# Second attention: TensorE transposes replaced by transposing DMAs, with two sets of score banks

## The chip, the cores and the metric

One Trainium2 chip, one core. The metric is the time of one execution on the device in microseconds, the median of three runs; lower is better.

## What is computed

x is 4 batches of 1024 rows of 256. The block adds four terms to it, each on a layer norm of the sum so far:

```python
x = x + _L0_xattn_ref(_layernorm(x), ctx, mask, ...)   # one head over 77 keys
x = x + _L0_ffn_ref(_layernorm(x), ...)                # sigmoid gate, squared ReLU
x = x + _L1_xattn_ref(_layernorm(x), ctx, ctx, ...)    # 16 heads of 64, 77 keys each
x = x + _L1_ffn_ref(_layernorm(x), ...)                # int8-like quantised x, weights and hidden
```

The change concerns the third term and the weights of the fourth. In the third, q, k, v come from 256x1024 weights, the scores of 16 heads are softmaxed over the 77 context rows, and the context is multiplied by a 1024x256 matrix. In the fourth, gate, up and down weights (704x256, 704x256, 256x704) are rounded to integers by a scale for each row.

## The kernel before, in words

The rows of x are worked in NT = 32 tiles of 128. Stage 1 (first attention and first feed-forward) also builds, for the second attention, G1 = Wq1 K^T of each batch (256 x 1232: 16 heads by 77 keys) and VW1 = V Wo (1232 keys, padded to NJ = 10 chunks of 128, by 256). Both are kept as a pair of f16 arrays, a high part and the rest, and every product of two such pairs takes three matmuls (high by high, high by low, low by high).

Stage 2, the second attention, is `step3`, written once for each engine. A step s works on several tiles at once: layer norm 3 of tile s+1, the softmax of tile s, the product with VW1 of tile s-1, and residual, layer norm 4 and largest value of tile s-2. `run_steps3` (L406) writes out the first and the last steps and loops over the rest four at a time. Each engine runs its own list in order and waits on semaphores. For one tile:

- PE (L1436): `scores` in three groups of heads (6, 5, 5) of six matmuls and one for the mask, into banks 0, 1, 2; ten f32 transposes (L1460) of the normalised probabilities `attn` into banks 4, 5, 7; two f32 transposes (L1469) of the normalised x; then 30 matmuls of 256 columns into bank 6. All matmuls are recorded at L1312.
- DVE (L1112): for each group of heads the maximum (`largest`, L1128), the subtraction into `es` (`shift`, L1136), the sum (`sums`, L1144), then reciprocals (L1152); the two layer norms (L971, L976, L982, L986), the low part of x (L1195), the residual (L1158) and a maximum over xn4 (L1203).
- ACT (L728): the exponentials (L752), and from the transpose banks an f32 copy (L742) and an f16 copy (L743) of the probabilities.
- POOL (L571): the reciprocal square root of each layer norm (L522, a power), `scale_probs` (L590: es times the reciprocal sums, 847 and 385 columns) and `low` (L582: f32 copy minus f16 copy, in three pieces).

A score bank is written anew when `shift` of the tile before has read it. `es`, `attn`, `aTf` and the f16 pair `aT` exist once.

The weights of the last stage are loaded at the end of stage 1 and quantised at the end of stage 2: `row_scales` (L1091 on) and `integers` (L1102, L1104) on DVE, `round_weights` (L724) on ACT, transposes on PE (L1491) and copies on ACT (L778). Those of w_down come inside stage 3 (`down_weights`, after the third of eight groups of four tiles). Stage 3 transposes its quantised x by a DMA from the SP queue (L487), 128 x 1024 elements of bf16 (256 KB) in each of eight DMAs, and ends with the down product and the stores.

## Time and profile before

| | us |
|---|---|
| median of 3 runs (lowest to highest) | 698.98 (697.71 to 700.29) |
| the profiled execution, its own time | 698.29 |
| its span, first to last instruction | 696.4 |
| granted TensorE clock, mean | 0.949 |
| PE / DVE / POOL / ACT busy | 605.6 / 557.1 / 350.8 / 322.3 |
| share of PE in the chain that ended last | 46% |

The clock is a share of full speed: 1.00 is 2.4 GHz, 0.50 is 1.2 GHz. Stage 1 ends at 290.8 us, stage 2 (32 tiles) runs to 585.9, stage 3 from there to the end. The span is cut by stage to read it, since shares of the whole mix stages with different limits. Matmul durations are modelled; starts are good. A start-to-start distance on one engine tells what an instruction costs there, since a record can overlap the next by some 0.09 us.

### The profile page before, as it was taken

To read this page: it belongs to the slowest core of one execution; us is meant where nothing else is said; L and a number is where in the kernel's file an instruction comes from. 1 tells how busy PE (TensorE), PEld (TensorE's weight loads), DVE (VectorE), ACT (ScalarE), POOL (GpSimd) and SP (SyncE) were. 2 spreads that over 40 slices of the span, in tenths; PEclk is the share of its full clock that TensorE was granted. 3 is DMA by queue.
4 is the path that set the end of the run, shared out by engine and by line. 5 is a ranking of instruction groups with operands and counts; after the bars stand their busy time and mean duration, and the time that the engine had idled before them with its cause. 6 is when DMAs were issued, how large, how long until landed. Compare 5 with 4: busy or idle time off the path is not lost.

```text
span 696.4 us, 14565 instructions
## 1 busy us (share of the span) xinstructions
PE 605.6 (87%) x3912; PEld 441.2 (63%) x3912; DVE 557.1 (80%) x1588; ACT 322.3 (46%) x733; POOL 350.8 (50%) x479
## 2 busy tenths in 40 slices
PE   3775999999999999789999999999999984888485
PEld 2554877877778787456767676767676763232164
DVE  3576887888878887589989998989898987689756
ACT  1222334344343343245545454545454565678693
POOL 2012344343443444157777777777777762356431
PEclk9957999999999999899999999999999996899879
DMA  8900000000000000300000000000000000323098
GB/s 278 336 3 0 2 1 1 0 0 0 0 0 0 0 2 2 125 0 2 2 0 0 0 0 0 0 0 0 0 0 0 0 1 13 72 61 83 0 313 291
DMA packets 27940, 27.67 MB, mean 40 GB/s; under 512 B 11087, under 2 KB 23942, under 8 KB 27910
## 3 DMA queue, kind: packets, MB, share of 16 engines
q1 hardware_dynamic: 23493, 19.00, 9.0%
q0 software_dynamic: 3312, 8.13, 3.4%
q10 hardware_dynamic: 1104, 0.17, 0.1%
q8 instruction: 14, 0.23, 0.1%
q14 instruction: 17, 0.13, 0.1%
HBM read 12.88 MB, written 4.19 MB: 25 GB/s over the span
## 4 chain that ended last, share of the span: by engine, by line
PE 46%; issue 24%; ACT 9%; DVE 9%; POOL 8%; DMA 2%; DVEq 1%; POOLq 0%; SPq 0%; ACTq 0%
PE bank L1312 39%; PE bank L1460 5%; POOL small L522 3%; POOL work L553 2%; ACT work L829 2%; POOL arena L619 2%; DVE small L971 2%; ACT work L793 1%; ACT work L695 1%; DVE work L986 1%; DMA arena<-in_L_xattn_Wo 1%; DMA work<-work 1%; PE bank L1469 1%; ACT work L787 1%; ACT work L685 1%
## 5 line engine op out<-in xcount | busy, mean ns | idle before, releaser
L1312 PE MATMUL bank<-arena,work 128*128 (+3 forms) x1536 | 231.8, 300 | 10.0 <-DVE work L1195 3.7
L1312 PEld LDWEIGHTS bank<-arena,work 128*128 128x128 f16 x1536 | 142.5, 98 | 80.6 <-issue 24.3
L522 POOL TENSOR_TENSOR small<-small 128x1 f32<-128x1 f32 x128 | 70.3, 549 | 196.2 <-DVE small L982 196.2
L1312 PE MATMUL bank<-work 128*128 128x256 f32 (+5 forms) x704 | 136.2, 338 | 11.5 <-POOL work L545 8.6
L1312 PEld LDWEIGHTS bank<-work 128*128 128x128 f32 (+1 forms) x704 | 100.1, 197 | 28.8 <-issue 9.8
L582 POOL TENSOR_TENSOR work<-work 128x384 f16<-128x384 f32 (+1 forms) x96 | 95.7, 996 | 39.4 <-ACT work L743 37.4
L742 ACT ACTIVATE work<-bank 128x384 f32<-128x384 f32 (+1 forms) x96 | 51.5, 537 | 134.2 <-PE bank L1460 134.2
L590 POOL TENSOR_TENSOR work<-work,small 128x847 f32<-128x847 f32 x64 | 76.5, 1217 | 15.8 <-DVE small L1152 15.8
L1128 DVE TENSOR_REDUCE small<-bank 128x5 f32<-128x385 f32 (+1 forms) x96 | 55.9, 583 | 16.0 <-PE bank L1312 16.0
L752 ACT ACTIVATE work<-work,small 128x385 f32<-128x385 f32 (+1 forms) x96 | 64.3, 670 | 6.9 <-DVE work L1136 6.9
L1144 DVE TENSOR_REDUCE small<-work 128x5 f32<-128x385 f32 (+1 forms) x96 | 55.1, 574 | 5.3 <-ACT work L752 4.9
L1136 DVE TENSOR_TENSOR work<-bank,small 128x385 f32<-128x385 f32 (+1 forms) x96 | 55.9, 582 | 2.1
L971 DVE BATCH_NORM_STATS2 small<-x_sb 128x6 f32 (+1 forms) x128 | 53.5, 418 | 1.9 <-ACT arena L655 0.4
L743 ACT ACTIVATE work<-bank 128x384 f16<-128x384 f32 (+1 forms) x96 | 52.0, 541 | 0.0
L986 DVE TENSOR_SCALAR work<-x_sb,small 128x256 f32 (+1 forms) x96 | 45.7, 476 | 6.8 <-POOL small L522 2.9
L1312 PE MATMUL bank<-work,arena 128*128 128x154 f32 (+3 forms) x272 | 47.7, 302 | 0.6 <-ACT work L655 0.6
L619 POOL TENSOR_TENSOR arena<-work 128x512 f32<-128x512 f32 x24 | 30.2, 1269 | 30.7 <-ACT work L793 30.7
L1040 DVE SCALAR_TENSOR_TENSOR arena<-bank,small,arena 128x308 f32 (+1 forms) x32 | 17.2, 539 | 31.6 <-ACT arena L704 31.6
L1460 PE MATMUL bank<-ident,work 128*128 128x128 f32 x320 | 40.5, 274 | 2.0 <-POOL work L590 2.0
L1312 PEld LDWEIGHTS bank<-work,arena 128*128 128x128 f32 x272 | 40.4, 201 | 2.8 <-issue 1.2
L681 ACT ACTIVATE work<-bank 128x256 f32<-128x256 f32 x32 | 12.3, 384 | 63.0 <-PE bank L1312 63.0
L787 ACT ACTIVATE work<-bank,small 128x512 f32<-128x512 f32 x48 | 31.9, 688 | 18.7 <-PE bank L1312 9.4
(172 smaller groups left out, 1011.1 us busy)
## 6 DMA issues: line engine op xcount, KB each, us to landing
work<-work POOLq DMA_DIRECT2D x16, 384.0 KB, 4.4
x_sb<-in_x SPq DMA_DIRECT2D x4, 1024.0 KB, 12.4
out_x<-x_sb SPq DMA_DIRECT2D x8, 512.0 KB, 4.8
work<-work POOLq DMA_DIRECT2D x7, 256.0 KB, 2.3
arena<-in_L_xattn_Wk SPq DMA_DIRECT2D x1, 1024.0 KB, 10.2
arena<-in_L_xattn_Wq SPq DMA_DIRECT2D x1, 1024.0 KB, 12.0
xn<-in_L_xattn_Wv SPq DMA_DIRECT2D x1, 1024.0 KB, 6.0
xn<-in_L_xattn_Wo SPq DMA_DIRECT2D x1, 1024.0 KB, 9.1
```

Of the source, the lines that this page charges most:

```text
L522: nc.gpsimd.tensor_tensor(rs, ve, neghalf, ALU.pow).then_inc(n[tag + "_rstd"], 1)
L582: nc.gpsimd.tensor_tensor(aT[1][:, a:b_, :].rearrange("p j t -> p (j t)"), aTf[:, a * P:b_ * P], aT[0][:, a:b_, :].rearrange("p j t -> p ( ...
L590: nc.gpsimd.tensor_tensor(attn[:, h0 * L:(h0 + nh) * L].rearrange("p (h k) -> p h k", h=nh), es[:, h0 * L:(h0 + nh) * L].rearrange("p (h k ...
L743: nc.scalar.activation(aT[0][:, a:b_, :].rearrange("p j t -> p (j t)"), src, ACT.Copy, scale=PROB_SCALE)\
L752: nc.scalar.activation(part, part, ACT.Exp, scale=unscale[:, 0:1]).then_inc(n["exp3_done"], 1)
L971: v.bn_stats(st, tile(i)).then_inc(n[tag + "_stats"], 1)
L986: v.tensor_scalar(dst, tile(i), mv[:, 0:1], rs, ALU.subtract, ALU.mult).then_inc(n[ready], 1)
L1128: v.tensor_reduce(mx3[:, h0:h0 + nh], banks[q][:, 0:nh * L].rearrange("p (h k) -> p h k", h=nh), AX.X, ALU.max).then_inc(n["max3_ready"], 1)
L1136: v.tensor_tensor(es[:, h0 * L:(h0 + nh) * L].rearrange("p (h k) -> p h k", h=nh), banks[q][:, 0:nh * L].rearrange("p (h k) -> p h k", h=n ...
L1144: v.tensor_reduce(sum3[:, h0:h0 + nh], es[:, h0 * L:(h0 + nh) * L] .rearrange("p (h k) -> p h k", h=nh), AX.X, ALU.add).then_inc(n["sum3_r ...
L1312: return nc.tensor.matmul(o_, l, r, start=start, stop=stop)
L1460: last = nc.tensor.transpose(banks[ABANK[q]][:, (jj - a) * P:(jj - a + 1) * P], attn[:, jj * P:(jj + 1) * P], ident[:, :])
```

## The change

**Transposes.** The twelve TensorE transposes of a tile go. POOL scales `es` in place, ACT writes the f16 high part into `P16` (`high`), POOL the low part beside it (`low`), and one DMA from the SP queue transposes both parts, 128 x 2560 elements of f16 (640 KB), into `aT`. The normalised x goes the same way through `x16` (128 x 512, 128 KB) into `xT3`. A step waits for the DMA's semaphore before its 30 matmuls.

**Buffers and order.** `es`, `P16`, `aT`, `xT3` exist twice; the scores use banks 0 to 2 and 3 to 5 in turn, the product banks 6 and 7. The pipeline is longer: at step s, layer norm 3 is of tile s+2, the softmax of s, scaling and splitting of s-1, the product of s-2, the tail of s-3. All steps are written out; there is no loop.

**Layer norms.** ACT normalises both (x times rs plus nm); POOL makes nm after each power. DVE loses two normalisations, the low part of x and one reciprocal, and gains a scaling of the sums.

**Weights.** Row scales move to steps 3, 5, 7 (DVE), rounding to int8 to steps 4, 6, 8 (ACT), a widening DMA from POOL to steps 5, 7, 9, a transposing DMA to steps 6, 8, 10 (SP). `down_weights` and the transposes at the end of stage 2 go; two small matmuls for the down scales stay.

The diff, cut to what the prediction speaks of; its parts are, in order: buffers, the order of steps, SP, POOL (four parts), ACT (two), DVE (six), PE (four) and DVE in stage 3's weights.

```diff
 used[0] = 0
+es = [wk(KEYS) for _ in range(2)]
+P16 = [wk(NJ * P).bitcast(F16).rearrange("p (l k) -> p l k", l=2) for _ in range(2)]
+aT = [wk(NJ * P).bitcast(F16).rearrange("p (j t) -> p j t", t=P) for _ in range(2)]
 xn3 = wk(D)
-xT3 = [wk(D // 2).bitcast(F16).rearrange("p (c t) -> p c t", c=NC) for _ in range(2)]
-es = wk(KEYS)
-attn = wk(NJ * P)
-aTf = wk(NJ * P)
-aT = [wk(NJ * P // 2).bitcast(F16).rearrange("p (j t) -> p j t", j=NJ) for _ in range(2)]
-gb = wk(NI * D // 2).bitcast(BF16).rearrange("p (m n) -> p m n", m=NI)
-ub = wk(NI * D // 2).bitcast(BF16).rearrange("p (m n) -> p m n", m=NI)
+x16 = wk(D).bitcast(F16).rearrange("p (l c) -> p l c", l=2)
+xT3 = [wk(D).bitcast(F16).rearrange("p (j t) -> p j t", t=P) for _ in range(2)]
...
-def run_steps3(eng, step):
-    for s in range(-1, 3):
-        step(s, True, s >= 0, s >= 1, s >= 2)
-    with eng.Fori(0, (NT - 4) // UNROLL) as g:
-        for r in range(UNROLL):
-            step(g * UNROLL + (3 + r), True, True, True, True)
-    for s in range(NT - 1, NT + 2):
-        step(s, False, s < NT, s < NT + 1, True)
+FIRST3, LAST3 = -2, NT + 3
+def steps3(step):
+    for s in range(FIRST3, LAST3 + 1):
+        step(s, 0 <= s + 2 < NT, 0 <= s < NT, 0 <= s - 1 < NT, 0 <= s - 2 < NT, 0 <= s - 3 < NT)
...
+        def transpose_probs():
+            sp.wait_ge(n["P16_ready"], 2 * i + 2)
+            wait(sp, n["attn3_out"], i - 1)
+            sp.dma_start_transpose(aT[i % 2][:, :, :], P16[i % 2].rearrange("p l k -> p (l k)"))\
+                .then_inc(landed("aT_ready", i)[0], 16)
+        def transpose_x():
+            sp.wait_ge(n["x16_ready"], s + 3)
+            wait(sp, n["scores3_done"], 3 * (s + 1))
+            sp.dma_start_transpose(xT3[s % 2][:, :, :], x16.rearrange("p l c -> p (l c)"))\
+                .then_inc(landed("xT3_ready", s + 2)[0], 16)
+        if ln3:
+            transpose_x()
+        if probs:
+            transpose_probs()
+        k = (s - 6) // 2
+        if s % 2 == 0 and 0 <= k < 3:
+            sp.wait_ge(n0[f"w_widened_{k}"], 16)
+            sp.dma_start_transpose((wgT, wuT, wdT)[k].rearrange("p a n -> p (a n)")
+                                   .rearrange("p (a n) -> p a n", n=P), wb[k])\
+                .then_inc(n0[f"w_transposed_{k}"], 16)
+    steps3(step3)
...
+        def scale_probs(e):
+            h0, nh = HALVES[e]
+            pool.wait_ge(n["rec3_ready"], i + 1)
+            part = es[i % 2][:, h0 * L:(h0 + nh) * L].rearrange("p (h k) -> p h k", h=nh)
+            nc.gpsimd.tensor_tensor(part, part, rec3[:, h0:h0 + nh].unsqueeze(2).to_broadcast([P, nh, L]),
+                                    ALU.mult).then_inc(n["probs3_ready"], 1)
+        def low(e):
+            h0, nh = HALVES[e]
+            cols_ = slice(h0 * L, (h0 + nh) * L)
+            pool.wait_ge(n["P16_high"], 2 * i + e + 1)
+            if i >= 2:
+                pool.wait_ge(*landed("aT_ready", i - 2))
+            nc.gpsimd.tensor_tensor(P16[i % 2][:, 1, cols_], es[i % 2][:, cols_], P16[i % 2][:, 0, cols_],
+                                    ALU.subtract).then_inc(n["P16_ready"], 1)
...
+            pool.wait_ge(n["ln3_var_eps"], s + 3)
+            wait(pool, n["xn3_ready"], s + 2)
+            nc.gpsimd.tensor_tensor(rs3, ve3, neghalf, ALU.pow).then_inc(n["ln3_rstd"], 1)
+            pool.wait_ge(n["ln3_rstd"], s + 3)
+            nc.gpsimd.tensor_scalar(nm3, mv3[:, 0:1], rs3, -1.0, ALU.mult, ALU.mult).then_inc(n["ln3_shift"], 1)
...
+        if probs:
+            scale_probs(0)
+            scale_probs(1)
+        if tail:
+            pool.wait_ge(n["ln4_var_eps"], j + 1)
+            wait(pool, n["xn4_ready"], j)
+            nc.gpsimd.tensor_tensor(rs4, ve4, neghalf, ALU.pow).then_inc(n["ln4_rstd"], 1)
+            pool.wait_ge(n["ln4_rstd"], j + 1)
+            nc.gpsimd.tensor_scalar(nm4, mv4[:, 0:1], rs4, -1.0, ALU.mult, ALU.mult).then_inc(n["ln4_shift"], 1)
+        if probs:
             low(0)
             low(1)
...
+        if ln3:
+            pool.wait_ge(n["x16_high"], s + 3)
+            nc.gpsimd.tensor_tensor(x16[:, 1, :], xn3, x16[:, 0, :], ALU.subtract).then_inc(n["x16_ready"], 1)
+        k = (s - 5) // 2
+        if s % 2 == 1 and 0 <= k < 3:
+            pool.wait_ge(n0["w_integers"], k + 1)
+            nc.gpsimd.dma_start(wb[k], wq8[k]).then_inc(n0[f"w_widened_{k}"], 16)
+    steps3(step3)
...
+        def high(e):
+            h0, nh = HALVES[e]
+            cols_ = slice(h0 * L, (h0 + nh) * L)
+            act.wait_ge(n["probs3_ready"], 2 * i + e + 1)
+            if i >= 2:
+                act.wait_ge(*landed("aT_ready", i - 2))
+            nc.scalar.activation(P16[i % 2][:, 0, cols_], es[i % 2][:, cols_], ACT.Copy).then_inc(n["P16_high"], 1)
+        if ln3:
+            act.wait_ge(n["ln3_shift"], s + 3)
+            wait(act, n["x16_ready"], s + 2)
+            nc.scalar.activation(xn3, tile(s + 2), ACT.Identity, scale=rs3, bias=nm3).then_inc(n["xn3_ready"], 1)
+            act.wait_ge(n["xn3_ready"], s + 3)
+            if s >= -1:
+                act.wait_ge(*landed("xT3_ready", s + 1))
+            nc.scalar.activation(x16[:, 0, :], xn3, ACT.Copy).then_inc(n["x16_high"], 1)
         if soft:
             exps(0)
-        if prod:
-            high(2)
+        if probs:
+            high(0)
         if soft:
...
+        if probs:
+            high(1)
+        if tail:
+            act.wait_ge(n["ln4_shift"], j + 1)
+            if j == LATE:
+                for k in range(3):
+                    act.wait_ge(n0[f"w_transposed_{k}"], 16)
+            nc.scalar.activation(xn4[:, j, :], tile(j), ACT.Identity, scale=rs4, bias=nm4).then_inc(n["xn4_ready"], 1)
         if soft:
             exps(2)
+        if s in (4, 6, 8):
+            integer_weights((s - 4) // 2)
...
+        if s == 3:
             dve.wait_ge(n0["w_ffn1_loaded"], 80)
-            dve.wait_ge(n0["w_rows_zeroed"], 2)
-            row_scales(0)
-        if isinstance(s, int) and s == NT:
-            integers(0)
-            row_scales(1)
-        if isinstance(s, int) and s == NT + 1:
-            integers(1)
+            dve.wait_ge(wz, 2)
+        if s in (3, 5, 7):
+            row_scales((s - 3) // 2)
+        if s == 9:
+            spread_scales()
...
+            if s >= 2:
+                dve.wait_ge(n["P16_ready"], 2 * (s - 2) + (q + 2) // 2)
...
+        def reciprocals():
+            dve.wait_ge(n["sum3_ready"], 3 * s + 3)
+            v.tensor_scalar(sum3s, sum3, 1.0 / PROB_SCALE, None, ALU.mult).then_inc(n["sum3_scaled"], 1)
+            wait(dve, n["probs3_ready"], 2 * s)
+            dve.wait_ge(n["sum3_scaled"], s + 1)
+            v.reciprocal(rec3, sum3s).then_inc(n["rec3_ready"], 1)
         if ln3:
-            stats(n, "ln3", s + 1, st3)
+            stats(n, "ln3", s + 2, st3)
         if tail:
-            dve.wait_ge(n["attn3_out"], i + 1)
-            v.scalar_tensor_tensor(tile(i), banks[6][:, 0:D], unscale[:, 1:2], tile(i), ALU.mult, ALU.add)\
+            dve.wait_ge(n["attn3_out"], j + 1)
+            v.scalar_tensor_tensor(tile(j), banks[6 + j % 2][:, 0:D], unscale[:, 1:2], tile(j), ALU.mult, ALU.add)\
                 .then_inc(n["x_after_attn3"], 1)
         if ln3:
-            moments(n, "ln3", s + 1, st3, mv3)
+            wait(dve, n["ln3_shift"], s + 2)
+            moments(n, "ln3", s + 2, st3, mv3)
...
-            add_eps(n, "ln3", s + 1, mv3, ve3)
+            dve.wait_ge(n["ln3_moments"], s + 3)
+            v.tensor_scalar(ve3, mv3[:, 1:2], EPS, XN_SCALE ** -2, ALU.add, ALU.mult).then_inc(n["ln3_var_eps"], 1)
...
+            dve.wait_ge(n["xn4_ready"], j + 1)
+            v.tensor_reduce(amax[:, j:j + 1], xn4[:, j, :], AX.X, ALU.max,
+                            apply_absolute_value=True).then_inc(n["absmax_ready"], 1)
         if soft:
             sums(2)
-            reciprocals(1)
-        if tail:
-            dve.wait_ge(n["xn4_ready"], i + 1)
-            v.tensor_reduce(amax[:, bass.ds(i, 1)], xn4[:, i, :], AX.X, ALU.max,
-                            apply_absolute_value=True).then_inc(n["absmax_ready"], 1)
+            reciprocals()
...
+            wait(pe, n["scores3_shifted"], 3 * (s - 2) + q + 1)
+            o_ = banks[3 * (s % 2) + q][:, 0:nh * L]
+            for l, r in ((0, 0), (0, 1), (1, 0)):
+                for c in range(NC):
+                    mm(o_, xT3[s % 2][:, l * NC + c, :], G1[r][:, batch(s), c, h0 * L:(h0 + nh) * L],
                        c == 0 and l + r == 0, False)
...
+            wait(pe, n["x_after_attn3"], i - 1)
+            pe.wait_ge(*landed("aT_ready", i))
+            o_ = banks[6 + i % 2][:, 0:D]
+            for jj in range(NJ):
+                for r in range(2):
+                    mm(o_, aT[i % 2][:, jj, :], VW1[r][:, batch(i), jj, :], jj + r == 0, False)
+            for jj in range(NJ):
+                last = mm(o_, aT[i % 2][:, NJ + jj, :], VW1[0][:, batch(i), jj, :], False, jj == NJ - 1)
             last.then_inc(n["attn3_out"], 1)
...
-    for u in range(2 * NC):
-        pe.wait_ge(n0["w_quantised"], u // NC + 1)
-        for m in range(NI):
-            last = nc.tensor.transpose(banks[u][:, :].bitcast(BF16)[:, m * P:(m + 1) * P],
...
-            nc.tensor.transpose(view[0:IR, D + c * P:D + (c + 1) * P], db[:, c, full * P:I], identb[:, :])
-        for c in range(NC):
-            last = mm(banks[0][:, D + c * P:D + (c + 1) * P], sdB[:, c, :], ident[:, :], True, True)
-        last.then_inc(n0["w_down_transposed"], 1)
+    pe.wait_ge(n0["sd_spread"], NC)
...
     share_max(n["xmax_spread"], n["xmax_steps"])
-    for g in range(DOWN_AT):
+    for k in range(2):
```

Three places show the new order. PE, one step of tile s near the start, written-out steps: before (the numbers are tiles' sizes; L1460 transposes `attn`, L1469 the normalised x):

```order
L1312 MATMUL bank<-arena,work 128x462 [waits scores3_shifted,xT3_ready]
L1312 MATMUL bank<-arena,work 128x462 x5
L1312 MATMUL bank<-mask,ones 128x462
L1312 MATMUL bank<-arena,work 128x385 [waits scores3_shifted]
L1312 MATMUL bank<-arena,work 128x385 x5
L1312 MATMUL bank<-mask,ones 128x385
L1460 MATMUL bank<-ident,work 128x128 [waits aT_high,attn3_normalised]
L1460 MATMUL bank<-ident,work 128x128 x2
```

and now, product and then the next scores (`aT_ready_0` and `xT3_ready_1` are raised by DMAs):

```order
L1333 MATMUL bank6<-arena,work 128x256 [waits aT_ready_0,x_after_attn3]
L1333 MATMUL bank6<-arena,work 128x256 x29
L1333 MATMUL bank3<-arena,work 128x462 [waits scores3_shifted,xT3_ready_1]
L1333 MATMUL bank3<-arena,work 128x462 x5
L1333 MATMUL bank3<-mask3,ones3 128x462
L1333 MATMUL bank4<-arena,work 128x385 [waits scores3_shifted]
```

The transposes between the groups are gone, and the scores of the next tile stand behind a product that waits for a DMA.

POOL, one step, before:

```order
L522 TENSOR_TENSOR small<-small 128x1 [waits xn3_ready,ln3_var_eps]
L582 TENSOR_TENSOR work<-work 128x384 [waits aT_high,attn3_out]
L582 TENSOR_TENSOR work<-work 128x512 [waits aT_high,attn3_out]
L522 TENSOR_TENSOR small<-small 128x1 [waits ln4_var_eps]
L582 TENSOR_TENSOR work<-work 128x384 [waits aT_high,attn3_out]
L590 TENSOR_TENSOR work<-work,small 128x847 [waits rec3_ready,attn3_transposed]
L590 TENSOR_TENSOR work<-work,small 128x385 [waits rec3_ready,attn3_transposed]
```

and now:

```order
L624 TENSOR_TENSOR small<-small 128x1 [waits xn3_ready,ln3_var_eps]
L626 TENSOR_SCALAR small<-small 128x1 [waits ln3_rstd]
L609 TENSOR_TENSOR work<-work,small 128x847 [waits rec3_ready]
L609 TENSOR_TENSOR work<-work,small 128x385 [waits rec3_ready]
L633 TENSOR_TENSOR small<-small 128x1 [waits xn4_ready,ln4_var_eps]
L635 TENSOR_SCALAR small<-small 128x1 [waits ln4_rstd]
L618 TENSOR_TENSOR work<-work 128x847 [waits aT_ready_1,P16_high]
L618 TENSOR_TENSOR work<-work 128x385 [waits aT_ready_1,P16_high]
L641 TENSOR_TENSOR work<-work 128x256 [waits x16_high]
```

The scaling and the low part of one tile now stand in the same step, with both powers and both shifts ahead of the low part and the low part of x behind it.

SP, in the steady steps, two DMAs for each tile (none before):

```order
L498 DMA_TRANSPOSE work<-work 128x4x128 [waits scores3_done,x16_ready]
L492 DMA_TRANSPOSE work<-work 128x20x128 [waits attn3_out,P16_ready]
L498 DMA_TRANSPOSE work<-work 128x4x128 [waits scores3_done,x16_ready]
L492 DMA_TRANSPOSE work<-work 128x20x128 [waits attn3_out,P16_ready]
L498 DMA_TRANSPOSE work<-work 128x4x128 [waits scores3_done,x16_ready]
```

The DMA of the probabilities stands behind that of x, whose `x16_ready` is POOL's last instruction of the step.

## Rows read from the trace of the kernel before

**Rows 1.** The page, part 1: busy us, share of the span, instructions.

```profile
PE 605.6 (87%) x3912; PEld 441.2 (63%) x3912; DVE 557.1 (80%) x1588; ACT 322.3 (46%) x733; POOL 350.8 (50%) x479
```

**Rows 2.** Windows: us; busy PE, PEld, DVE, ACT, POOL; clock; DMA share; GB/s.

```profile
290.80:562.90 272.10, 265.89 (x1915) 186.29 (x1916) 244.30 (x671) 135.70 (x304) 193.33 (x211) 0.99 0.00 1
562.90:585.90 23.00, 16.28 (x124) 11.93 (x122) 18.90 (x40) 14.59 (x31) 11.15 (x13) 0.85 0.00 1
```

**Rows 3.** Timeline of one step and its predecessor: start, us, engine, line, tiles, count.

```profile
440.75 0.36 PE L1312 MATMUL bank<-mask,ones 128*128 x1
...
448.70 0.42 DVE L971 BATCH_NORM_STATS2 small<-x_sb 128x6 f32 x1
...
449.41 0.36 PE L1312 MATMUL bank<-mask,ones 128*128 x1
...
449.61 1.14 PE L1312 MATMUL bank<-arena,work 128*128 x6
...
449.81 0.64 DVE L1128 TENSOR_REDUCE small<-bank 128x6 f32<-128x462 f32 x1 [0.22 <-PE bank L1312]
...
450.37 0.14 DVE L982 TENSOR_SCALAR small<-small 128x1 f32<-128x1 f32 x1
...
450.59 0.55 POOL L522 TENSOR_TENSOR small<-small 128x1 f32<-128x1 f32 x1 [0.74 <-DVE small L982]
...
450.75 1.25 PE L1460 MATMUL bank<-ident,work 128*128 128x128 f32 x10
...
452.99 0.38 PE L1469 MATMUL bank<-ident,work 128*128 128x128 f32 x2
...
453.40 3.67 PE L1312 MATMUL bank<-arena,work 128*128 x30
```

**Rows 4.** Groups of instructions by shape: busy us, mean ns, idle before.

```profile
L522 POOL TENSOR_TENSOR small<-small 128x1 f32<-128x1 f32 x128 | 70.3, 549 | 196.2 <-DVE small L982 196.2
...
L537 POOL COPY work<-work 128x2 f32<-128x2 f32 x28 | 7.0, 251 | 0.0
...
L590 POOL TENSOR_TENSOR work<-work,small 128x847 f32<-128x847 f32 x32 | 51.3, 1603 | 15.8 <-DVE small L1152 15.8
...
L590 POOL TENSOR_TENSOR work<-work,small 128x385 f32<-128x385 f32 x32 | 26.6, 831 | 0.0
...
L582 POOL TENSOR_TENSOR work<-work 128x384 f16<-128x384 f32 x64 | 58.6, 916 | 37.4 <-ACT work L743 37.4
...
L582 POOL TENSOR_TENSOR work<-work 128x512 f16<-128x512 f32 x32 | 37.1, 1158 | 2.1
...
L553 POOL TENSOR_TENSOR work<-work 128x256 f32<-128x256 f32 x32 | 19.6, 612 | 5.1 <-ACT work L695 4.9
...
L752 ACT ACTIVATE work<-work,small 128x385 f32<-128x385 f32 x64 | 41.9, 655 | 2.1 <-DVE work L1136 2.1
...
L724 ACT ACTIVATE arena<-arena,small 128x256 f32<-128x256 f32 x12 | 5.0, 494 | 0.8 <-DVE small L1097 0.8
```

**Rows 5.** The 256 KB transposing DMAs: issue on SP, landing; window of one.

```profile
L487 SPq DMA_TRANSPOSE work<-work x8: 1232/1232/1769, 589.6 to 641.1; - x8
...
DMA to landing us min/median/max: 3.1/3.1/3.3
...
594.60:596.00 1.40, 1.40 (x5) 0.56 (x4) 1.14 (x2) 0.44 (x2) 0.00 (x0) 0.50 1.00 187
```

**Rows 6.** Windows with an idle TensorE, and what the clock did next.

```profile
612.10:614.30 2.20, 0.00 (x0) 0.00 (x0) 2.17 (x6) 1.14 (x2) 0.92 (x1) 1.00 0.27 47
...
615.10:618.50 3.40, 3.40 (x15) 1.56 (x13) 3.40 (x7) 2.40 (x4) 1.85 (x2) 0.50 0.25 80
...
296.60:299.30 2.70, 0.02 (x2) 0.01 (x1) 2.67 (x8) 1.50 (x3) 0.26 (x1) 1.00 0.00 0
...
299.30:303.00 3.70, 3.70 (x25) 2.58 (x26) 3.10 (x9) 0.66 (x2) 2.67 (x3) 1.00 0.00 0
```

**Rows 7.** Timeline, the last steps of the second attention, DVE.

```profile
574.60 1.75 DVE L1091 TENSOR_REDUCE su<-arena 128x6 f32<-128x1536 f32 x1
```

296 lines of the change are left out of this document (96 added, 200 removed).

## The prediction

> **What bounds the kernel now.** I read first the page's part 1, to see that no engine is the obvious limit: PE is busy 87% of the span and DVE 80% [rows 1]. These are averages over three stages, so the windows come next, cut at the ends of the stages. In the 272.1 us of the second attention's 32 regular steps PE is busy 265.9, DVE 244.3, POOL 193.3 and ACT 135.7, the clock at 0.99 [rows 2]. The reader should see that PE is full (98%) and DVE nearly (90%), POOL at 71%. The timeline of a step tells what PE is full of: the mask matmul that opens a step starts at 440.75 and again at 449.41, so a tile takes 8.66 us [rows 3]. The ten transposes take 1.25 us and the two of x about 0.22 in starts, 1.36 with their edges; the 30 product matmuls take 3.67 [rows 3]. Without transposes PE would need 8.66 - 1.36 = 7.3 us a tile. That is the gain on offer: 1.36 us for each of 32 tiles, 43 us. Groups, the transposing DMAs of stage 3, and the clock after an idle PE supply the prices below [rows 4 to 6].
>
> **What the engines do now for a tile.** PE: 7.3 us. DVE: 244.3 / 31.4 tiles = 7.8 busy; two normalisations and the low part of x go (they cost some 0.3 us each in starts), a reciprocal is swapped for a small scaling; about 6.9. POOL gains. Its two powers cost 0.549 each [rows 4]. The two shifts, one column each, are new; the nearest row is the copy of two columns, 0.251 (the power is the other end, 0.549). Scaling stays, 1.603 + 0.831. The low part comes in pieces of 847 and 385 columns: the rows for 384 and 512 columns give 0.916 and 1.158, so 1.9 ns a column, hence 1.79 and 0.92. The low part of x, 256 columns, is 0.65 (0.612 for 256 columns of f32, 0.67 by the f16 line) [rows 4]. Sum: 1.10 + 0.50 + 2.43 + 2.71 + 0.65 = 7.39, plus 0.09 twice where a shift waits for its own power: 7.57 us. ACT loses six copies and gains two normalisations (0.49 by the 256-column row), the f16 part of x and two f16 copies; it stays near 5 us. So no engine has more than 7.6 us of work a tile. By busy time alone the change would win 1 us a tile.
>
> **But the order makes a loop, and the loop is longer.** Follow the critical places in the order. At step s DVE cannot take the maximum of the first scores before PE has made them; PE makes them behind the product of tile s-3; that product waits for a DMA that was issued at step s-2, after POOL's last instruction of that step; and POOL's step could not begin before DVE's variance of step s-2, which stands right behind its score maximum. So from one maximum to that of two steps later everything below happens in a row, and nothing of it overlaps:
>
> 1. DVE, maximum and variance, from 449.81 to 450.51: 0.70 [rows 3].
> 2. POOL, its whole step: 7.57.
> 3. SP issues the DMA of x. Eight blocks of 128 columns took 1.232 us to issue [rows 5]; four by half: 0.62.
> 4. SP issues the DMA of the probabilities, 20 blocks. If an issue has one price, 1.23; if it goes by blocks, 3.08. The transfer in the trace begins as its issue ends, which speaks for counting both, but not for either price. I take 1.8, and keep both ends.
> 5. The transfer: 256 KB took 1.40 us at 187 GB/s [rows 5]; 640 KB by 2.5: 3.50. The 128 KB of x run beside the second issue.
> 6. Landing: 3.1 - 1.23 - 1.40 = 0.47 [rows 5].
> 7. PE, 30 matmuls of the product: 3.67; mask and six matmuls of the first scores, from 449.41 to 450.75: 1.34 [rows 3].
> 8. Four handoffs at 0.09 (450.51 to 450.59 is one): 0.36.
>
> The sum is 20.0 us for two tiles, **10.0 a tile**, against 8.66. With the low issue it is 9.7, with the high one 10.65. A tile is not slower than now only if the loop is below 17.3 us. The second set of score banks does not help, since the scores stand behind the product in PE's queue. DVE's and POOL's buffers are double, but their work for one tile is spread so that each hands over at the end of a step. Of the other new waits, ACT's on the DMA of x (ahead of its exponentials) and POOL's on `aT` of two tiles before are met about when they are asked: x was issued a step earlier, and its 128 KB land some 2.5 us after that (0.62 + 0.7 + 0.47 and handoffs), while POOL's next shift, for which ACT waits anyway, comes 2 us into the step.
>
> **The clock.** PE then works 14.6 us in two steps and is idle 5.4. The idle time does not spread: one of the two steps is paced by the chain inside a step (about 8 us, see the first rival), so the other carries most of it, some 4.5 us in one piece. In the trace PE was idle for 2.2 us from 612.1 and the clock then stood at 0.50, 1.2 GHz, from 615.1 to 618.5; after 2.7 idle us from 296.6, with full work before, it stayed at 1.00, 2.4 GHz [rows 6]. A gap of 4.5 us is longer than both, so I expect the clock to fall in most pairs of steps. A low stretch of 3.4 us costs up to 1.7 of PE's work, which lies in item 7 of the loop, 0.85 a tile; part of it falls into the idle time itself, so I take 0.6: **10.6 a tile**.
>
> **The rest.** Filling and draining: the first scores now need ACT's normalisation, POOL and a DMA (0.49 + 0.4 + 0.65 + 1.23 + 0.7 + 0.47 = 3.9 us where two transposes, a copy and the low part took about 1), and the last product waits for low parts, issue, transfer and landing, 2.7 + 1.8 + 3.5 + 0.5 = 8.5, where 2.65 us passed from the transposes to the product (450.75 to 453.40) [rows 3]. That is +9. Taking the weights out of the last three steps (23.0 us for steps with PE busy 16.3 [rows 2], two reductions of 1.75 [rows 7] among what DVE does there) gives back 4; the same reductions at steps 3, 5 and 7 cost 2 after what DVE's waits hide, and if DVE did not wait they would cost all of 5. ACT's rounding and the three transposing DMAs lie in time that ACT and SP spend waiting; if the loop were not the limit they would still be hidden on ACT. In stage 3, w_down's transposes and their stall go: 2.2 idle us and half of 3.4 slow ones [rows 6], 4 us back. Together +9 - 4 + 2 - 4 = +3. Stage 1 and the end are untouched. That the loops are written out is worth nothing in the sum: PE's issue is not what it waits for, at 98% busy.
>
> **Sum.** 29 steps are paced by the loop (32 less the filling). 29 x (10.6 - 8.66) = 56.3. The profiled execution took 698.3; 698.3 + 56.3 + 3 = 757.6, and the median of the runs stands 0.7 above that execution: **758 us**, 8.5% slower.
>
> A rule on the transfer: for 655,360 bytes the row gives 3.50 us. The Trainium skill (DMA: Bandwidth & Descriptors, Latency and other measured facts) gives DMA transposes 261 GB/s with a non-contiguous middle dimension, 350 to 400 if contiguous. By 261 the transfer is an estimated 2.5 us, a tile 0.5 less and the sum 743; the trace's 187 GB/s lies below either.
>
> **Rivals.**
>
> *The DMA path is short enough, and a step's own chain paces it (faster).* It decides once items 2 to 7 lose 3.6 us, so that the loop is under 16.4. Then a step goes from DVE's first statistics to its variance (448.70 to 450.51, 1.81), POOL's power, shift, scaling, power, shift (4.29), ACT's normalisation and last exponential (0.49 + 0.66 + 0.18), and DVE's last sum, scaling and reciprocal (1.08): 8.5, less 0.3 for overlapping records, 8.2. 29 x (8.2 - 8.66) = -13; 698.3 - 13 + 4 = 689. For it: POOL's spans are rough, and the issue may overlap its transfer. Against: the shortest values in the rows still sum to 19.5. A loop of 17.3 would give no change.
>
> *The loop holds and the clock does not fall.* 10.0 a tile: 698.3 + 39 + 3 = 741; with the low issue 732. For it: the second pair of rows 6. Against: the longer gap here.
>
> *Issue goes by blocks.* 10.65, and 0.85 for the clock, since the gap grows: 11.5 a tile, 698.3 + 82 + 3 = 784. For it: a transposing DMA is 1.23 us on SP for only eight blocks. Against: nothing in the trace has another size.
>
> *The change does not do what it says.* The order shows no transposes left on PE in the second attention, so this has no chance of its own.
>
> **How the numbers follow.** The forecast 0.45; loop without the clock 0.24; issue by blocks 0.12; faster rival 0.14; about no change 0.03; slower still by something unseen 0.02. From no change the measurement can tell 0.5%, 3.5 us. The first, second, third and last are slower: 0.83. Faster 0.14, the same 0.03. The range runs from 718, which takes in the loop without the clock with all its terms at their low ends (725) and a little of the way towards no change, to 788, just over the third rival: it leaves out the faster rival, no change, and the last.
>
> **What the profile would show.** Right: PE idle before the first matmul of the product, released by DMA, 4 us or more in every second step and little in the other; steps of DVE alternating, some 8 and 12 to 13 us; DVE waiting for PE at the residual or at the first maximum; product groups longer than 3.67 us where the clock is 0.5; POOL busy 7.4 us a tile; a landing of 5 to 7 us for 640 KB. Wrong: steps of 8.2 with PE released by DVE (first rival), or a clock of 1.00 throughout (second). If POOL's low part takes clearly less than 1.8 + 0.9, or the 640 KB land in 4 us, the loop shrinks by as much, and each microsecond is worth 14.5 us in the end.

## The result, and the profile after

The changed kernel takes 759.14 us (median of 4 runs, 758.73 to 762.00), the kernel before 698.88 beside it: ratio 1.0873, 95% interval 1.0844 to 1.0901. The profiled execution has a span of 757.1 us, 60.7 more than before, and a mean clock of 0.897.

Part 1 of the changed kernel's page, against [rows 1]:

```profile
PE 580.2 (77%) x3492; PEld 415.1 (55%) x3492; DVE 540.9 (71%) x1486; ACT 315.4 (42%) x664; POOL 378.1 (50%) x547
```

Every engine but POOL has less work than before, and none is busy over 77%. The windows of the changed kernel (columns as in [rows 2]), for regular steps of the second attention and for stage 3, say where it is idle. Stage 3 is counted here from its first gate and up matmul, at 657.2 us (592.9 before):

```profile
320.00:600.00 280.00, 208.85 (x1327) 140.56 (x1325) 204.72 (x505) 119.76 (x224) 188.95 (x237) 0.87 0.43 82
657.20:757.10 99.90, 73.00 (x386) 36.66 (x386) 71.91 (x132) 68.26 (x88) 41.88 (x46) 0.91 0.47 140
```

In the regular steps PE is busy 75% (98% before), DVE 73% (90%) and POOL 67% (71%). No engine is full, so the engines must be waiting for each other, and the question is in what order. The pace can be read from one instruction that DVE executes once for each tile, the reciprocals: from those of the fourth tile to those of the last, 28 tiles take 300.0 us, 10.71 each; the same starts before give 8.79. That is 53.9 of the 60.7 us. The fourth tile comes 6.4 us later (filling), from the last reciprocals to stage 3 is 4.0 longer, and stage 3 is 3.6 shorter (99.9 against 103.5).

The chain of waits by engine and line, 320 to 600 us of the changed kernel (us in total, times, longest):

```profile
ACT work L797 <- POOL small L626: 156.9, 26, 9.5
POOL small L624 <- DVE small L1203: 85.8, 26, 6.5
...
PE bank L1333 <- DMA work<-work: 71.1, 15, 6.2
DVE x_sb L1194 <- PE bank L1333: 37.2, 13, 4.3
DVE small L1162 <- PE bank L1333: 10.4, 13, 0.8
```

Read as a circle: POOL waits for DVE's variance (L1203), DVE for PE (residual L1194, first maximum L1162), PE for the DMA, and the DMA comes after POOL. PE's waits, and DVE's waits for PE, come only 13 to 15 times in some 26 steps: every second step. The timeline shows two steps, with the rows of the circle alone (L498 is the DMA of x, L492 that of the probabilities):

```profile
482.28 0.67 POOL L641 TENSOR_TENSOR work<-work 128x256 f16<-128x256 f32 x1
...
482.98 1.19 SPq L498 DMA_TRANSPOSE work<-work  x1
...
484.26 3.32 SPq L492 DMA_TRANSPOSE work<-work  x1
...
484.32 0.55 POOL L624 TENSOR_TENSOR small<-small 128x1 f32<-128x1 f32 x1 [1.37 <-DVE small L1203]
...
489.34 5.93 PE L1333 MATMUL bank<-arena,work 128*128 128x256 f16 x36 [5.31 <-DMA work<-work]
...
491.73 1.19 SPq L498 DMA_TRANSPOSE work<-work  x1
...
493.01 3.11 SPq L492 DMA_TRANSPOSE work<-work  x1
...
494.14 0.48 DVE L1194 SCALAR_TENSOR_TENSOR x_sb<-bank,small,x_sb 128x256 f32<-128x256 f32 x1 [2.39 <-PE bank L1333]
...
495.50 0.64 DVE L1162 TENSOR_REDUCE small<-bank 128x6 f32<-128x462 f32 x1 [0.79 <-PE bank L1333]
...
496.28 0.55 POOL L624 TENSOR_TENSOR small<-small 128x1 f32<-128x1 f32 x1 [4.58 <-DVE small L1203]
...
498.03 4.61 PE L1333 MATMUL bank<-arena,work 128*128 128x256 f16 x36 [0.27 <-DMA work<-work]
...
503.69 1.19 SPq L498 DMA_TRANSPOSE work<-work  x1
...
504.84 0.55 POOL L624 TENSOR_TENSOR small<-small 128x1 f32<-128x1 f32 x1 [1.18 <-DVE small L1203]
...
504.97 3.10 SPq L492 DMA_TRANSPOSE work<-work  x1
```

PE is idle 5.31 us before one product and 0.27 before the next; POOL starts its steps 11.96 us apart here and 8.6 at the next. One turn of the circle goes from one issue of the probabilities' DMA (484.26) to that of two steps later (504.97): from issue to the product's first matmul 5.08 (484.26 to 489.34), product and first scores 6.16 (to 495.50), maximum to POOL's start 0.78 (to 496.28), POOL's step to the issue of x 7.41 (to 503.69), x's issue 1.28. The sum is 20.7. This pair of steps is the shortest of the regular ones; the mean over 14 pairs is 21.4, and the difference lies mostly in the product, as the clock shows.

The clock in the same stretch of the changed kernel (windows: from the last 0.6 us of the idle time on, and at the next product):

```profile
488.70:492.10 3.40, 2.76 (x14) 1.93 (x15) 2.48 (x6) 1.21 (x3) 3.00 (x3) 0.50 0.02 5
...
498.00:502.40 4.40, 4.37 (x36) 3.54 (x37) 3.66 (x9) 3.62 (x7) 4.30 (x6) 1.00 0.00 0
```

After the 5.31 idle us the granted clock is 0.50, 1.2 GHz, and 36 matmuls are 5.93 us; at 2.4 GHz the same 36 are 4.61. The 13 products behind a long idle time between 320 and 600 us take from 5.92 to 7.52 us, 6.57 on the mean, which is 1.96 over 4.61. So the product shown is nearly the shortest of them, and with the mean product the turn comes to 21.35.

### The profile page after: what moved, and what is told of

Read it like the earlier page. It is cut to its first block and busy times, and to the rows that moved or that the text cites. A ratio compares the mean times of both kernels' runs of the same rounds, so it can differ in the third digit from the quotient of the medians.

```text
span 757.1 us, 11908 instructions
## 1 busy us (share of the span) xinstructions
PE 580.2 (77%) x3492; PEld 415.1 (55%) x3492; DVE 540.9 (71%) x1486; ACT 315.4 (42%) x664; POOL 378.1 (50%) x547
## 5 line engine op out<-in xcount | busy, mean ns | idle before, releaser
L1333 PE MATMUL bank<-arena,work 128*128 128x256 f16 (+2 forms) x1536 | 255.3, 327 | 101.0 <-DMA work<-work 100.9
L1333 PEld LDWEIGHTS bank<-arena,work 128*128 128x128 f16 x1536 | 164.6, 108 | 179.6 <-issue 100.2
L553 POOL TENSOR_TENSOR small<-small 128x1 f32<-128x1 f32 x64 | 35.1, 549 | 157.8 <-DVE small L1016 157.8
L797 ACT ACTIVATE work<-x_sb,small 128x256 f32<-128x256 f32 x32 | 19.2, 600 | 182.4 <-POOL small L626 182.4
L618 POOL TENSOR_TENSOR work<-work 128x847 f16<-128x847 f32 x64 | 85.3, 1355 | 1.4 <-ACT work L792 1.4
L624 POOL TENSOR_TENSOR small<-small 128x1 f32<-128x1 f32 x32 | 17.6, 550 | 99.5 <-DVE small L1203 99.5
L1162 DVE TENSOR_REDUCE small<-bank 128x5 f32<-128x385 f32 (+1 forms) x96 | 54.8, 571 | 16.9 <-PE bank L1333 16.9
L784 ACT ACTIVATE work<-work,small 128x385 f32<-128x385 f32 (+1 forms) x96 | 59.7, 623 | 13.3 <-DVE work L1171 13.3
L1005 DVE BATCH_NORM_STATS2 small<-x_sb 128x6 f32<-128x256 f32 (+1 forms) x128 | 52.1, 407 | 1.1 <-ACT arena L695 0.4
L1194 DVE SCALAR_TENSOR_TENSOR x_sb<-bank,small,x_sb 128x256 f32<-128x256 f32 x32 | 15.0, 468 | 51.5 <-PE bank L1333 51.5
L792 ACT ACTIVATE work<-work 128x847 f16<-128x847 f32 x64 | 45.2, 708 | 3.6 <-POOL work L609 3.6
```

Source lines behind the costliest of these rows:

```text
L553: nc.gpsimd.tensor_tensor(rs, ve, neghalf, ALU.pow).then_inc(n[tag + "_rstd"], 1)
L618: nc.gpsimd.tensor_tensor(P16[i % 2][:, 1, cols_], es[i % 2][:, cols_], P16[i % 2][:, 0, cols_], ALU.subtract).then_inc(n["P16_ready"], 1)
L784: nc.scalar.activation(part, part, ACT.Exp, scale=unscale[:, 0:1]).then_inc(n["exp3_done"], 1)
L792: nc.scalar.activation(P16[i % 2][:, 0, cols_], es[i % 2][:, cols_], ACT.Copy).then_inc(n["P16_high"], 1)
L1005: v.bn_stats(st, tile(i)).then_inc(n[tag + "_stats"], 1)
L1162: v.tensor_reduce(mx3[:, h0:h0 + nh], banks[3 * (s % 2) + q][:, 0:nh * L] .rearrange("p (h k) -> p h k", h=nh), AX.X, ALU.max).then_inc(n[ ...
```

## The experiments

All times have the kernel before on the same chip beside them (medians 698.5 to 699.7); two edited kernels are compared with each other across chips, so a difference of 1 or 2 us between them is not told from none. "Pace" is the mean distance of DVE's reciprocals from the fourth tile to the last, in us a tile.

| kernel | median us | ratio to before (95%) | pace | mean clock |
|---|---|---|---|---|
| before | 698.9 | 1 | 8.79 | 0.949 |
| changed | 759.1 | 1.087 (1.084 to 1.090) | 10.71 | 0.897 |
| e5_second_x | 780.2 | 1.117 (1.115 to 1.120) | 11.42 | 0.877 |
| e7_tensor_tensor | 757.6 | 1.085 (1.083 to 1.087) | 10.70 | 0.894 |
| e2_deep | 756.4 | 1.083 (1.079 to 1.086) | 10.63 | 0.901 |
| e6_swap | 751.3 | 1.075 (1.073 to 1.077) | 10.50 | 0.908 |
| e1_ahead | 742.9 | 1.062 (1.059 to 1.066) | 10.21 | 0.895 |
| e4_fill | 741.2 | 1.060 (1.056 to 1.064) | 10.13 | 0.936 |
| e9_two_dmas | 701.4 | 1.003 (1.001 to 1.005) | 8.92 | 0.947 |
| e3_both | 699.5 | 1.001 (0.999 to 1.003) | 8.72 | 0.935 |
| e8_short | 684.7 | 0.982 (0.979 to 0.985) | 8.19 | 0.951 |
| e10_psum | 677.7 | 0.969 (0.966 to 0.972) | 7.95 | 0.943 |
| e11_variance | 664.6 | 0.951 (0.947 to 0.956) | 7.62 | 0.944 |
| e12_all | 663.4 | 0.950 (0.946 to 0.953) | 7.63 | 0.943 |

### Is it a circle over two steps? e1, e2 and e3

e1_ahead, on PE:

```diff
+                u = s + 1
...
-                    wait(pe, n["scores3_shifted"], 3 * (s - 2) + q + 1)
-                    o_ = banks[3 * (s % 2) + q][:, 0:nh * L]
+                    wait(pe, n["scores3_shifted"], 3 * (u - 2) + q + 1)
+                    o_ = banks[3 * (u % 2) + q][:, 0:nh * L]
...
-                if soft:
-                    pe.wait_ge(*landed("xT3_ready", s))
+                if 0 <= s + 1 < NT:
+                    pe.wait_ge(*landed("xT3_ready", s + 1))
```

The matmuls themselves take u for s too.

> The changed kernel with one edit: at step s TensorE computes the scores of tile s+1 (ahead of the product of tile s-2) where it computed those of tile s. Same work, another place in the order. Loop theory (SP's issue, transfer, product, scores of the next tile, maximum, POOL's step go round every two steps): the maximum at step s no longer stands behind the product of that same step but of the step before, so the loop is entered only through the residual and the second statistics; each of the 29 paced steps loses about 0.45 us, so about 10.2 a tile where the changed kernel has 10.7, in all about 745 us (740 to 752). Rival, POOL or DVE simply has too much work a tile: their work is the same, so 759 within 3. Rival, a single step's own chain from statistics to reciprocals paces it: 759 too, since that chain is not touched. Rival, the half clock alone: 759 within 3, since TensorE's work and its wait for the DMA stay.

742.9 us, 10.21 a tile: 16.3 us less, as the circle forecast, where each rival had no change.

e2_deep, on all engines:

```diff
-        FIRST3, LAST3 = -2, NT + 3
+        FIRST3, LAST3 = -2, NT + 4
...
-                step(s, 0 <= s + 2 < NT, 0 <= s < NT, 0 <= s - 1 < NT, 0 <= s - 2 < NT, 0 <= s - 3 < NT)
+                step(s, 0 <= s + 2 < NT, 0 <= s < NT, 0 <= s - 1 < NT, 0 <= s - 2 < NT, 0 <= s - 4 < NT)
...
-                n, i, j = n3, s - 1, s - 3
+                n, i, j = n3, s - 1, s - 4
```

> The changed kernel with one edit: residual, fourth layer norm and its maximum are done for tile s-4 at step s (they were for s-3), one more step at the end. Loop theory: the residual no longer waits for the product of the step just before, but the first maximum still stands behind TensorE's scores, which stand behind that product, so the loop is as long as it was: no gain, 759 and up to 8 us more for the added step at the end (757 to 768). Rival, it is DVE's residual waiting for TensorE (the largest idle time of DVE in the groups, 37 us between 320 and 600 us) that costs the time: then some 50 of the 60 us lost come back, 705 to 715. Rivals of work (POOL, DVE) or of the half clock: no change beyond the added step.

756.4 us, 10.63 a tile: 0.6 us under the forecast's range, and its interval against the kernel before (1.079 to 1.086) overlaps that of the changed kernel, so a gain is not shown. The residual's waits are gone, and the wait has moved to the first maximum: two rows of the waits of e2_deep, 320 to 600 us:

```profile
PE bank L1333 <- DMA work<-work: 69.0, 15, 5.6
DVE small L1162 <- PE bank L1333: 51.2, 14, 5.3
```

DVE's longest wait was removed and the kernel is hardly faster (2.7 us): the same idle time stands at the next instruction that needs PE (37.2 + 10.4 before the edit, 51.2 after).

e3_both has both edits.

> Both edits: scores of tile s+1 at step s, and the tail for tile s-4. Loop theory: every way back from the product to DVE's statistics now needs one step more, the loop spans three steps instead of two, (21.4 to 23)/3 is 7.1 to 7.7 us a tile, and a step's own chain of about 8.2 to 8.6 decides; TensorE's idle time spreads and its clock stays up. 29 x (8.5 - 10.7) = -64, +4 for the added step: about 699 us (690 to 712), half-clock stretches few, steps of DVE no longer alternating. If each edit only removes its own wait: the sum of what the two did alone. Rivals of work (POOL 7.6 us a tile would allow it; DVE too) differ only if their work is really larger than I read: 735 or more. Half clock as a cause of its own and not a result of the loop: 740 to 760.

699.5 us, 8.72 a tile. Alone, the edits gave 16.3 and 2.7 us; together 59.7. This is what a circle with two ways back does, from the product through the next scores to the first maximum, and from the product through the residual to the second statistics and the variance. Each edit opens one of them, and only both make the circle go over three steps. Windows of e3_both:

```profile
320.00:560.00 240.00, 200.84 (x1394) 134.56 (x1392) 208.50 (x521) 124.69 (x233) 197.86 (x246) 0.97 0.51 100
```

The engines do the same work in less time, and the clock stands at 0.97 here without an edit to keep it there. The rivals of too much work on an engine and of the clock as a cause of its own are out.

### The price of the clock: e4

```diff
+                    for _ in range(14):
+                        mm(banks[6 + i % 2][:, D:2 * D], ones3[:, :],
+                           mask3.rearrange("p b k -> p (b k)")[:, 0:D], True, True)
                     pe.wait_ge(*landed("aT_ready", i))
```

> The changed kernel with 14 matmuls of 256 columns added in each step right before TensorE waits for the DMA of the product (about 1.5 us at full clock, into columns of the product's bank that nothing reads): they use part of the time in which TensorE would stand idle. They add work, and the output is the same. Clock theory, as predicted (the fall of the clock costs 0.6 a tile): the half-clock stretches go from one in two steps to few, and the time falls to about 745 (740 to 752). Loop theory without a price on the clock: nothing gained, and since every second step has only 0 to 0.3 us of idle time before its product, up to 0.7 a tile lost: 759 to 780, whatever the clock does. Rival, TensorE is short of time: + 14 x 0.107 x 32 = +48 us.

741.2 us: 14 matmuls more in each of 32 steps, and 17.9 us less. The timeline of e4_fill at one product:

```profile
386.57 1.86 PE L1333 MATMUL bank<-mask,ones 128*128 128x385 bf16 x15
389.36 4.62 PE L1333 MATMUL bank<-arena,work 128*128 128x256 f16 x36 [0.92 <-DMA work<-work]
```

The idle time no longer stands in one piece in every second step: it is spread over both, 1.86 of filling and some 1 us of waiting in each, and the 36 matmuls take 4.62, the full rate. From 381.5 to 461.4 us the granted clock is 1.00 throughout, and there eight tiles take 79.8 us, 9.98 each. By e4 the circle alone is thus worth 10.0 a tile and the clock 0.73 on top (0.6 predicted). By the lengths of the changed kernel's own products the clock costs 1.96 in two steps, 0.98 a tile, and the circle alone is worth 9.7. The runs do not settle between the two, since e4's stretch has the filling in it, and one of the weights' DMAs (at 406.9 us). Later in e4_fill the clock falls again in a few pairs, and its mean pace is 10.13.

### Does SP's issue lie on the circle? e5 and e6

e5_second_x, on SP (ACT waits for the landing of the second DMA too, where it waits for that of x):

```diff
+                    wait(sp, n["second_x"], 16 * (s + 2))
+                    sp.dma_start_transpose(sdrow[:, :].bitcast(F16).rearrange("p (j t) -> p j t", t=P),
+                                           x16.rearrange("p l c -> p (l c)")).then_inc(n["second_x"], 16)
                     sp.dma_start_transpose(xT3[s % 2][:, :, :], x16.rearrange("p l c -> p (l c)"))\
```

> The changed kernel with one edit: SP issues a second transposing DMA of x16 (128 KB, into a buffer that nothing reads in this stage) just ahead of the real one. No engine gets work but SP. It stands on the path between POOL's last instruction of a step and the DMA of the probabilities. Loop theory: one such issue more in two steps, 1.19 us by the issue of the first one, so 14.5 x 1.19 = +17 us, 776 (772 to 782, the upper end if the added transfer of 128 KB also slows the 640 KB behind it). Rival, a step's own chain or the work of an engine paces: SP's issues are hidden, 759 within 4. Rival, the transfer alone paces and the issues overlap it (DMA engines shared, 128 KB at the rate of some 200 GB/s = 0.65 us a step): +9 to +19, told from the first by the start of the 640 KB issue after POOL's last piece.

780.2 us, 21.0 more, 0.71 a tile or 1.42 in a pair of steps. The timeline of SP in e5_second_x:

```profile
493.65 1.19 SPq L499 DMA_TRANSPOSE sdrow<-work  x1
494.89 1.26 SPq L501 DMA_TRANSPOSE work<-work  x1
496.25 3.07 SPq L492 DMA_TRANSPOSE work<-work  x1
```

The probabilities' issue starts 2.60 us after the first DMA, 1.28 in the changed kernel: 1.32 of the 1.42 is this, so it is mostly the issue that counts and not the 128 KB more to move. SP has no busy column in the page, and its two issues a step still lie on the circle that sets the pace.

e6_swap issues the probabilities first:

```diff
-                if ln3:
-                    transpose_x()
                 if probs:
                     transpose_probs()
+                if ln3:
+                    transpose_x()
```

> The changed kernel with one edit: SP issues the DMA of the probabilities first and that of x second. Same work. Loop theory: 1.19 us of issue leave the loop of two steps, 14.5 x 1.19 = -17, 742; but x then lands later (after 3.1 of issue, 1.2 and its own landing, some 5.5 us after POOL's last piece), and ACT's f16 copy of the next x and TensorE's scores wait for it, so I expect less than the whole: 749 (740 to 756). Rivals of work or of the step's own chain: no gain, 759 or slower by the later landing of x. If the 640 KB DMA is what the clock hangs on, half-clock stretches stay one in two steps here.

751.3 us: of the 1.28 us in two steps only 0.42 came back. What stands in the way is a new wait, ACT's for the landing of x, which comes ahead of its exponentials: in the changed kernel 3.4 us from 320 to 600, in e6_swap

```profile
ACT work L801 <- DMA work<-work: 57.1, 26, 4.6
```

### One DMA or two for the probabilities: e9

```diff
-                    sp.wait_ge(n["P16_ready"], 2 * i + 2)
+                    sp.wait_ge(n["P16_high"], 2 * i + 2)
                     wait(sp, n["attn3_out"], i - 1)
-                    sp.dma_start_transpose(aT[i % 2][:, :, :], P16[i % 2].rearrange("p l k -> p (l k)"))\
-                        .then_inc(landed("aT_ready", i)[0], 16)
+                    sp.dma_start_transpose(aT[i % 2][:, 0:NJ, :], P16[i % 2][:, 0, :])\
+                        .then_inc(landed("aTh_ready", i)[0], 16)
...
+                    sp.wait_ge(n["P16_ready"], 2 * i + 2)
+                    sp.dma_start_transpose(aT[i % 2][:, NJ:2 * NJ, :], P16[i % 2][:, 1, :])\
+                        .then_inc(landed("aT_ready", i)[0], 16)
```

PE waits for the high part before 20 matmuls and for the low part before the last 10. ACT, before it writes a high part, now asks for the landing of the high part of two tiles before (`aTh_ready`) and no longer for both.

> The changed kernel with one edit: the two f16 parts of the probabilities go in two transposing DMAs of 320 KB, the high part's issued as soon as ACT has written it (ahead of x and of POOL's low part), the low part's last; TensorE waits for the high part before its first 20 product matmuls and for the low part before the last 10. Same bytes, same work. Loop theory: behind POOL's last piece there are then x's issue 1.19, half of the issue (1.55) and half of the transfer, and only 10 of 30 matmuls behind the last landing: 1.6 + 2.4 = 4 us leave the 21.4 of two steps, the loop comes to 17.4 (8.7 a tile) and the clock stays up for want of long idle times, so the step's own chain of about 8.5 decides: 759 - 29 x 2.2 = 695 (690 to 706), half-clock stretches few. Rival, the bytes through the DMA engines pace (a third DMA has costs of its own): 759 or more. Rival, POOL's or DVE's work: 759. If only the issue and the transfer count and not the early start of the product: 21.4 - 1.6, 9.9 a tile, 736.

701.4 us, 57.7 less than with one DMA, by far the largest effect of a single edit. It does three things at once: the high part leaves while POOL still works on the low one, the last issue and transfer are half as long, and only 10 of 30 matmuls stand behind the last landing. The forecast added these up; no run has them apart. The instructions of lines L492 (high) and L497 (low) of e9_two_dmas, and their landings:

```profile
L492 SPq DMA_TRANSPOSE work<-work x32: 1260/1336/2247, 307.1 to 580.5; - x32
...
DMA to landing us min/median/max: 3.3/3.4/3.6
L497 SPq DMA_TRANSPOSE work<-work x32: 1260/1402/2415, 310.7 to 583.5; - x32
...
DMA to landing us min/median/max: 3.3/3.5/4.8
```

It came out 6 us above the forecast of 695, within its range; the steps are 8.6 us with a longer one now and then (8.92 on the mean), and which wait makes those was not followed.

### The chain inside a step: e7, e8, e10, e11

e7_tensor_tensor, on DVE:

```diff
-                    v.tensor_scalar(sum3s, sum3, 1.0 / PROB_SCALE, None, ALU.mult).then_inc(n["sum3_scaled"], 1)
+                    v.tensor_tensor(sum3s, sum3, inv_scale.to_broadcast([P, H]), ALU.mult).then_inc(n["sum3_scaled"], 1)
```

> The changed kernel with one edit: DVE scales the 16 sums by a tensor_tensor with a constant column instead of a tensor_scalar. In the profile of the changed kernel this instruction of 16 columns has a mean of 786 ns and ends when POOL's instruction of the same moment ends. Theory: it is held until POOL is between two instructions; then as tensor_tensor it takes 0.1 to 0.25 us and DVE has some 0.5 us less in each step. Rival: it is slow by itself (its own wait or its form), and the mean stays over 0.6 us. On the time: loop theory, this stands behind the maximum and variance, at the end of DVE's part of a step, where only the next step's start hangs on it; in the short one of two steps perhaps 0.3: 759, down to 753. If DVE's length of a step paced the kernel: 29 x 0.5 = -15, 744.

757.6 us; the instruction did not get shorter. My theory that another form would not be held fell; whether it is held at all is taken up below. Rows of the groups, changed kernel (400 to 600 us) and then e7_tensor_tensor:

```profile
L1185 DVE TENSOR_SCALAR small<-small 128x16 f32<-128x16 f32 x19 | 14.9, 786 | 0.7
```

```profile
L1189 DVE TENSOR_TENSOR small<-small 128x16 f32<-128x16 f32 x19 | 15.2, 802 | 0.7
```

e8_short has the edits of e1, e2 and e7, and two moves: ACT's normalisations go behind the last exponentials, DVE's maximum of xn4 behind the reciprocals.

> Both edits of the three-step loop (scores of tile s+1 at step s, tail for tile s-4), and three that shorten the chain inside a step: ACT normalises the two layer norms behind the exponentials, DVE takes the maximum of the fourth layer norm behind the last sums and reciprocals, and the 16 sums are scaled by tensor_tensor. Same work in all. Theory: with the loop over three steps the step's own chain of 8.5 us decides, and what is taken out of it shows at once: 7.8 to 8.2 a tile, 699 - 29 x 0.5 = 684 (674 to 690), faster than either kernel. Rival, the loop (now 21.4 to 23 us over three steps, 7.1 to 7.7) or POOL's 7.6 us of work is the floor already: 690 to 699. Rival, the pace of three steps is set by the landing of x, which ACT needs: 699 or slower, with ACT waiting for DMA.

684.7 us, 1.8% faster than the kernel before (1.5 to 2.1). Most steps take 8.0 us, against 8.56 in e3_both: with the circle over three steps, what is taken out of the chain of a step shows. Which of the two moves and the new form brings how much was not taken apart.

e10_psum is e8_short with the scaled sums in PSUM, and PE asks for the reciprocals before it writes that bank again. The edit, against e8_short:

```diff
-                    v.tensor_tensor(sum3s, sum3, inv_scale.to_broadcast([P, H]), ALU.mult).then_inc(n["sum3_scaled"], 1)
+                    scaled = banks[3 * (s % 2) + 2][:, 5 * L:5 * L + H]
+                    v.tensor_scalar(scaled, sum3, 1.0 / PROB_SCALE, None, ALU.mult).then_inc(n["sum3_scaled"], 1)
...
+                    v.reciprocal(rec3, scaled).then_inc(n["rec3_ready"], 1)
```

> The kernel of three-step loop and shortened chain (e8_short), with the scaled sums written to unused columns of a score bank in PSUM, by tensor_scalar (where e8_short has a tensor_tensor with both inputs and its output in SBUF). In e8_short that instruction of 16 columns takes 455 ns, in the changed kernel 786, with tensor_tensor 802, and ends when POOL's instruction ends. Theory, DVE is held out by POOL where it uses a second path into SBUF (one-source f32 from SBUF to SBUF, or two SBUF inputs): with its output in PSUM it is not, and takes 0.1 to 0.25 us. It stands in the chain of a step, which now paces (8.02 a tile): 7.7, 684.7 - 29 x 0.3 = 676 (672 to 681). Rival, it is held for another reason (the semaphore of the reduction before it): 455 ns and 685 as before.

677.7 us, 7.0 less than e8_short. The group's row in e8_short (400 to 540 us) and then in e10_psum (400 to 520 us):

```profile
L1189 DVE TENSOR_TENSOR small<-small 128x16 f32<-128x16 f32 x17 | 7.7, 455 | 0.6
```

```profile
L1185 DVE TENSOR_SCALAR bank<-small 128x16 f32<-128x16 f32 x15 | 2.7, 178 | 0.5
```

The fair comparison is with e8_short, where the instruction stands at the same place of the step: 178 ns instead of 455, and the step 0.28 us shorter. The form changed as well as where it writes, but the changed kernel has this same tensor_scalar within SBUF at 786 ns, and e7 has the tensor_tensor at 802, so neither form by itself makes it short.

e11_variance, built on e10_psum, moves one instruction of 0.14 us ahead of one of 0.61:

```diff
-                if soft:
-                    largest(0)
                 if ln3:
                     dve.wait_ge(n["ln3_moments"], s + 3)
                     v.tensor_scalar(ve3, mv3[:, 1:2], EPS, XN_SCALE ** -2, ALU.add, ALU.mult).then_inc(n["ln3_var_eps"], 1)
+                if soft:
+                    largest(0)
```

> The same as e10_psum, and DVE takes the variance of the third layer norm ahead of the first score maximum (it stood behind it), so that POOL's step starts 0.55 to 0.6 us sooner after DVE's statistics. Same work. If the ring of a step (DVE's statistics and variance, POOL's power, shift and scaling, ACT's high part and exponentials, DVE's sums and reciprocals) paces e10_psum: up to 0.4 a tile less, until POOL's 7.4 us of work is the floor: 7.4 to 7.5 a tile, 676 - 29 x 0.2 = 670 (664 to 675). If DVE's own work already paces (7.1 and what it waits): nothing, 676, as DVE's work is the same; between the two, 673.

664.6 us, 13.1 less than e10_psum. Windows of e11_variance:

```profile
400.00:500.00 100.00, 96.09 (x698) 67.24 (x697) 92.78 (x260) 59.55 (x109) 97.34 (x123) 1.00 0.59 108
```

PE 96%, DVE 93%, POOL 97%, clock 1.00: now the engines' work is the limit, the state that the count of work in the prediction (7.3, 6.9, 7.6 us a tile) promised; most steps take 7.4 us.

### The same edit without the circle: e12

> The kernel of e11_variance with the edit of e9_two_dmas on top (the high part's and the low part's DMA apart). In the changed kernel that edit was worth 58 us. Theory: in e11_variance the way through the DMA is spread over three steps and nothing waits for it in most steps (TensorE 5.0 us in 120), POOL is busy 97% and paces; so the same edit is worth nothing in the regular steps, and only the drain gets shorter by one half of a DMA and 20 matmuls, some 3 us, against one more issue a step that nobody waits for: 662 (659 to 666). Rival, the path through the DMA still counts: a gain of 10 or more, 655 or less. Rival, a DMA more in each step has a price of its own: 668 or more.

e12_all is e11_variance with the edit of e9. It takes 663.4 us. Against e11_variance the intervals overlap: the edit that gave 57.7 us where the circle ran through the DMA gives nothing that can be told where it does not.

## Why the prediction was right, step by step

759.1 came for 758 forecast, and the mechanism is shown by e1 to e5 and e9, in sign and in size: a circle over two steps through DVE, POOL, SP, the DMA and PE, lengthened by the fall of the clock. That the time itself is met to 1.1 us is luck in part, since errors cancel at three places: two terms of the circle against each other, the clock against the rest of the circle, and the pace against the filling and draining.

- **Pace.** 10.6 against 8.66 was forecast, 1.94 more; 10.71 against 8.79 measured, 1.92. That the regular distance before is 8.66 in one step and 8.79 on the mean cost nothing, as both sides moved.
- **Item 1, maximum and variance:** 0.70 and a handoff, 0.78 measured. **Item 2, POOL:** 7.57, measured 7.39; its large pieces (1795 and 915 ns) are the estimates to 5 ns.
- **Item 3, x's issue:** mis-sized. I halved the 1.23 of eight blocks to 0.62; four blocks take 1.19, 1.28 from start to start. Short by 0.66. The filling, in the same prediction, has 1.23 for this very issue.
- **Items 4 to 6, the probabilities' DMA:** 1.8 + 3.50 + 0.47 = 5.77 was forecast, 4.9 from issue to landing and 5.08 to the first matmul measured. The issue is 3.10, even over the high bound, but it runs beside the transfer, which I had added. Too long by 0.7. These two terms cancel.
- **Item 7:** 5.01 was forecast for product and first scores; at full clock they take 4.84 in the changed kernel (6.16 less the 1.32 by which the product shown is over 4.61). I misread one row here: the mask matmul at 449.41 closes the first group of heads and does not open the step, and the six matmuls behind it are the second group's. The first group has as many, so the 1.34 stands.
- **The circle at full clock, and the clock:** with these items a turn comes to 19.4, where 20.0 was forecast; the fall of the clock adds 1.96 in two steps by the products' lengths, where 1.2 was forecast (0.98 a tile, or 0.73 by e4, instead of 0.6). 21.2 was forecast in all and 21.4 measured: these errors cancel too.
- **Alternating steps, idle PE of over 4 us in every second step, waits of DVE at residual and maximum, landing "5 to 7 us":** all there, the landing just below (4.9).
- **The rest:** 29 x 1.94 = 56.3 and +3 were forecast; 28 tiles brought 53.9, and +6.4 + 4.0 - 3.6 = +6.8 was measured beside them. Stage 3's -4 is right. The weights in steps 3, 5 and 7 are in the 53.9: those pairs of steps take 22.2, 22.2 and 21.6 us in the changed kernel, where the later pairs take 21.5 on the mean, some +1.5 for +2. Filling and draining with the weights taken out, +5, was 10.4: this term was half of what it should have been, and no run says which part of it grew.
- **The rivals.** "A step's own chain paces" decides below a circle of 16.4; e3 and e9 show what it is worth, 8.6 us a step against 8.2 forecast. DVE's last sum, scaling and reciprocal, 1.08 in the forecast, take 1.70 from start to start in the changed kernel (from 480.93 us), and most of the excess is the scaling, which is held by POOL there (below). Its sum also has +4 for the rest, where the forecast has +3. "Loop without the clock", 741: e4, which takes most of the slow stretches away, comes to 741.2; that it agrees so closely is chance, as e4 keeps some slow stretches and the larger filling. "Issue by blocks": the long issue is real, its price is not.
- **ACT's wait for x** was said to be met after some 2.5 us, but 0.62 + 0.7 + 0.47 is 1.8; 2.4 was measured, by an issue twice as long.

On the transfer, the rows of the changed kernel show 193 GB/s with all 16 DMA engines busy, from 1.2 us after the start of the issue (493.01) and while SP is still held by it (to 496.12):

```profile
494.20:497.60 3.40, 3.40 (x21) 1.80 (x19) 2.56 (x8) 0.37 (x1) 1.22 (x3) 1.00 1.01 193
```

The 261 GB/s or 350 to 400 GB/s of the Trainium skill (DMA: Bandwidth & Descriptors, Latency and other measured facts) are not reached here either: the trace has 193.

## What to carry to other kernels

When a change takes work off a full engine and puts a longer way between engines in its place, add up the way from one instruction to its own successor in a later step, through every engine, queue and DMA, and divide by the number of steps that it spans; if that is over the busiest engine's work, it is the pace, whatever the busy columns say (here 20 us over two steps, against 7.6 of POOL's work). Count every way back: one that stays as short as it was holds the whole, as e1, e2 and e3 show. What helps is to send a part as soon as it is ready (e9) or to let the way span one step more (e3). Then the chain inside a step paces, and moving an instruction of 0.14 us within it was worth 13 us (e11). Where the way through the DMA no longer paces, shortening it is worth nothing (e12).

## What the runs showed of the hardware that was not expected

**The issue of a transposing DMA has a floor and a jump.** SP is held 1.19 us for 4 blocks of 128 columns (128 KB), 1.23 for 8 [rows 5], 1.34 to 1.40 for 10 (medians of e9), and 3.10 for 20; with the 20 issued ahead of x (e6_swap) it is still 3.06. Sizes between 10 and 20 were not run, and nothing shows what holds SP so long at 20. Landing, counted from the start of the issue, is smooth: 2.4, 3.1, 3.4 and 4.9 us for 128, 256, 320 and 640 KB. From the first and last, that is 1.8 us and 210 GB/s, which gives 3.05 and 3.35 for the two between. So for the large DMA issue and transfer are not to be added.

**POOL holds DVE out of SBUF, for some forms.** In the timeline of the changed kernel the scaling of 16 sums begins while POOL writes a low part, and ends with it:

```profile
479.65 2.67 POOL L618 TENSOR_TENSOR work<-work 128x847 f16<-128x847 f32 x2
...
481.52 0.84 DVE L1185 TENSOR_SCALAR small<-small 128x16 f32<-128x16 f32 x1
...
482.28 0.67 POOL L641 TENSOR_TENSOR work<-work 128x256 f16<-128x256 f32 x1
```

The same instruction over all 32 tiles of the changed kernel (L1185), and then of e10_psum:

```profile
L1185 DVE TENSOR_SCALAR small<-small x32: 174/830/890, 302.1 to 630.6; 128x16 f32<-128x16 f32 x32
```

```profile
L1185 DVE TENSOR_SCALAR bank<-small x32: 177/178/179, 302.6 to 549.0; 128x16 f32<-128x16 f32 x32
```

The 174 ns are those of the first tile (302.13 us), the only one at which POOL has nothing running. In all 31 others of the changed kernel the instruction begins while POOL's L618 runs and ends 0.02 to 0.04 us after it. As tensor_tensor (e7) it is the same: 0.18 us at the first tile, and held at the 31 others. In e10_psum L618 is running at 31 of the 32 too, and the instruction, with its output in PSUM, takes 178 ns at each. So it is POOL's instruction that holds it, and writing to PSUM that frees it; this rules the form and the place in the step out as causes. In e8_short, where it comes earlier in the low part, it waits for the end of the first of POOL's two pieces alone, which makes the 455 ns. The reductions and the reciprocal (253 ns) beside the same work of POOL are not held, nor is the tensor_scalar of one column (L1220, 0.14 us at 486.30, inside POOL's scaling from 485.19 to 487.58), so it is not every tensor_scalar. The Trainium skill (SBUF — State Buffer, Who interferes with whom) says that one pair of ports is an exclusive lock between the two engines, taken by a DVE instruction in a 2-port mode, as tensor_scalar can be, or with two SBUF inputs; the held instructions of the changed kernel and of e7 agree with one half each.

**Work that nobody reads can pay.** 448 matmuls put into PE's idle time (e4) took 17.9 us off, because the matmuls behind them then ran at 2.4 GHz.
